# Issuing each 512-column score and maximum product as four with 32 stationary columns

**Profiler page.** How to read it: one execution, slowest core, us unless ns; L and a number is a source line. 1 busy time by engine, 2 the same in 40 slices (tenths; PEclk the granted TensorE clock), 3 DMA queues, 4 the chain that set the end, 5 groups by cost and what they waited for, 6 DMA issues and landing times.

```text
span 623.9 us, 12254 instructions
## 1 busy us (share of the span) xinstructions
PE 544.2 (87%) x3353; PEld 255.5 (41%) x3354; DVE 455.1 (73%) x1069; ACT 398.0 (64%) x662; POOL 262.7 (42%) x534
## 2 busy tenths in 40 slices
PE   3458999959999999999999999999999943999960
PEld 1212223323434344343434334433333233999950
DVE  8568887938788878878887887888786143777750
ACT  2302677737877786777678677767667812788850
POOL 6300322223555436455633644522240433277774
PEclk9855999979999999999999999999999965999995
DMA  6313113831131113112211411131110003121200
GB/s 158 81 57 106 45 52 104 252 105 50 46 90 58 46 41 115 53 49 67 80 42 39 116 54 52 53 98 41 43 55 2 0 18 86 37 70 56 63 35 15
DMA packets 32495, 40.96 MB, mean 66 GB/s; under 512 B 6158, under 2 KB 24769, under 8 KB 32460
## 3 DMA queue, kind: packets, MB, share of 16 engines
q1 hardware_dynamic: 29612, 36.05, 19.1%
q0 software_dynamic: 2272, 4.24, 2.0%
q10 hardware_dynamic: 576, 0.27, 0.1%
HBM read 28.64 MB, written 11.51 MB: 64 GB/s over the span
## 4 chain that ended last, share of the span: by engine, by line
PE 69%; DMA 7%; DVE 7%; issue 6%; POOL 5%; SPq 3%; ACT 2%; POOLq 0%; DVEq 0%; ACTq 0%
PE ps L1224 19%; PE ps L1205 19%; PE ps L1212 16%; DVE negm L709 3%; DMA out<-oT,out_number 2%; PE ps L1242 2%; PE ps L1462 2%; PE ps L1301 2%; PE ps L1231 1%; PE ps L1471 1%; POOL out L613 1%; PE ps L1272 1%; DMA ks<-k_parts 1%; DMA k_parts<-parts 1%; POOL frstd L601 1%
## 5 line engine op out<-in xcount | busy, mean ns | idle before, releaser
L709 DVE TENSOR_REDUCE negm<-ps 128x1 f32<-128x512 f32 x480 | 315.0, 688 | 75.8 <-PE ps L1205 74.1
L1026 ACT ACTIVATE probs<-ps 128x1024 f32<-128x1024 f32 x256 | 252.2, 1021 | 116.5 <-PE ps L1212 115.6
L1205 PE MATMUL ps<-ks,qs 96*128 96x512 bf16 x480 | 184.5, 389 | 12.7 <-DMA qs<-mrow 7.1
L1212 PE MATMUL ps<-qs,ks 96*128 96x512 bf16 x512 | 154.3, 385 | 0.2
L1224 PE MATMUL ps<-probs,vs 128*32 128x512 f32 x1024 | 137.3, 608 | 0.2 <-ACT probs L1026 0.2
L1205 PEld LDWEIGHTS ps<-ks,qs 96*128 96x128 bf16 x480 | 46.2, 98 | 169.7 <-DVE negm L709 141.4
L507 POOL CAST negm_p<-negm 128x16 bf16<-128x16 f32 x32 | 6.2, 195 | 148.1 <-DVE negm L709 121.8
L1212 PEld LDWEIGHTS ps<-qs,ks 96*128 96x128 bf16 x512 | 49.7, 99 | 44.9 <-ACT probs L1026 5.0
L1136 ACT ACTIVATE rest<-ps,probs 128x128 f32<-128x128 f32 x156 | 44.9, 381 | 12.5 <-PE ps L1462 12.3
L613 POOL DMA_INDIRECT out<-oT,out_number x36 | 37.2, 1033 | 15.6 <-issue 11.1
L1462 PE MATMUL ps<-rest,probs 128*128 128x128 f32 x312 | 42.8, 282 | 0.3 <-issue 0.3
(11 more groups left out here) (177 smaller groups left out, 610.9 us busy)
## 6 DMA issues: line engine op xcount, KB each, us to landing
qs<-q_parts SPq DMA_DIRECT2D x96, 96.0 KB
ks<-k_parts SPq DMA_DIRECT2D x32, 288.0 KB
q_parts<-parts SPq DMA_DIRECT2D x32, 96.0 KB, 2.3
k_parts<-parts SPq DMA_DIRECT2D x32, 96.0 KB, 2.4
probs<-routed SPq DMA_DIRECT2D x39, 65.0 KB, 1.8
x_sb<-z SPq DMA_DIRECT2D x8, 256.0 KB, 5.4
w_sb<-w SPq DMA_DIRECT2D x1, 2048.0 KB, 9.6
qs<-mrow SPq DMA_DIRECT2D x96, 4.0 KB
```

The costliest lines, as they stand in the source:

```text
L709: V.tensor_reduce(negm[:, par, qb, j:j + 1], ps[:, 4 + qb % 2, :], AX.X, ALU.max, negate=True)\
L1026: A.activation(probs[:, k:k + 2, :], ps[:, 2 * jp:2 * jp + 2, :], ACT.Exp, scale=SCALE)\
L1205: T.matmul(ps[:, 4 + qb % 2, :], qs[:, g, j, P * qb:P * (qb + 1)], ks[:, g, j, :], start=True, stop=True).then_inc(sm["max_ok"], 1)
L1212: last = T.matmul(ps[:, j, :], ks[:, g, j, P * kc:P * (kc + 1)], qs[:, g, j, :], start=True, stop=True)
```

**Old kernel.**

| | us |
|---|---|
| median of 3 timed runs | 625.6 |
| span of the profiled execution | 623.9 |
| TensorE matmul busy | 544.2 (87%) |
| TensorE weight load busy | 255.5 (41%) |
| VectorE busy | 455.1 (73%) |
| ScalarE busy | 398.0 (64%) |
| share of TensorE in the chain that ended last | 69% |
| of it the maxima, the scores and `pv` | 19%, 16%, 19% |

**Task.**

```python
zn = (z - mu) / jnp.sqrt(var + 1e-05) * ln_w + ln_b
qkv = (zn @ W_qkv + b_qkv).reshape(b, n, 3, H, DH)
scores = jnp.einsum('bhqd,bhkd->bhqk', q, k) * scale      # 8 x 16 x 512 x 512
attn = jax.nn.softmax(scores, axis=-1)
msa = jnp.einsum('bhqk,bhkd->bhqd', attn, v)
out = msa_cat @ W_proj + b_proj
x = _layernorm(x + z + out)
# then: gate, top 1 of 8 experts, gelu FFN (128 -> 512 -> 128), layer norm
```

**Modification.** Each maximum and each score product of 128 stationary columns and 512 moving columns becomes four products of 32 stationary columns and the same 512 moving columns. Each writes its own 32 partitions of the bank. Only the last of four releases the reader. All sizes in memory, the waits, the order of the work and the other matmuls stay.

```diff
@@ maximum_scores, scores
-                T.matmul(ps[:, 4 + qb % 2, :], qs[:, g, j, P * qb:P * (qb + 1)], ks[:, g, j, :],
-                         start=True, stop=True).then_inc(sm["max_ok"], 1)
+                for c in range(QB):
+                    last = T.matmul(ps[HW * c:HW * (c + 1), 4 + qb % 2, :],
+                                    qs[:, g, j, P * qb + HW * c:P * qb + HW * (c + 1)], ks[:, g, j, :],
+                                    start=True, stop=True)
+                last.then_inc(sm["max_ok"], 1)
...
-                last = T.matmul(ps[:, j, :], ks[:, g, j, P * kc:P * (kc + 1)], qs[:, g, j, :],
-                                start=True, stop=True)
+                for c in range(QB):
+                    last = T.matmul(ps[HW * c:HW * (c + 1), j, :],
+                                    ks[:, g, j, P * kc + HW * c:P * kc + HW * (c + 1)], qs[:, g, j, :],
+                                    start=True, stop=True)
@@ the maxima of the first two units
-                        T.matmul(ps[:, n % 6, :], qs[:, v, j, P * qb:P * (qb + 1)], ks[:, v, j, :],
-                                 start=True, stop=True).then_inc(sm["max_ok"], 1)
+                        for c in range(QB):
+                            last = T.matmul(ps[HW * c:HW * (c + 1), n % 6, :],
+                                            qs[:, v, j, P * qb + HW * c:P * qb + HW * (c + 1)], ks[:, v, j, :],
+                                            start=True, stop=True)
+                        last.then_inc(sm["max_ok"], 1)
```

**Forecast.** The prediction took TensorE to bound the kernel in the attention stage. From 625.6 us it added 10 us for stagger and subtracted 5 us for fewer width changes: about 630 us, range 615 to 666.

**Effect.** Change in run time: +0.29%.

The kernel takes 627.88 us (626.87 to 629.8, 20 runs) against 625.97 us (624.64 to 627.54, 20 runs): a ratio of 1.0029, 95% interval 1.002 to 1.0038. It is 1.9 us slower: the interval lies above 1, though the times of the two sets of runs overlap. The profiled execution has a span of 627.1 us, and TensorE's mean granted clock in it is 0.931, against 0.932 before.

The account below looks back on a forecast made before the run.

Parts of the forecast that it names:

- TensorE bounds the attention stage: In the attention stage TensorE is busy 59.86 of 60 us, so any score or maximum cost goes straight into the time.
- Narrow products run four at a time at the pace of a whole one: In scores and maxima, four narrow products run side by side and keep a full-width product's pace, about 0.215 us.
- a loss of 0.01 us per group, 10 us in all: In a steady row of narrow groups, stagger costs 0.01 us per group; 1,024 groups make +10 us.
- The 0.03 us that the estimate came from: In the product with the values, four passes cost about 0.03 us more than one; a third was taken per group.
- Each change of width costs about 0.1 us: At each change between wide and narrow, about 0.1 us; a sequence in the middle has 38 before and 38 after.
- a maximum before narrow work: A whole maximum before or after narrow work was taken to need 0.32 us instead of 0.215.
- The first sequence and the last two gain 5 us: Fewer width changes, some 30 in the first sequence and 8 in each of the last two, gain about 5 us together.
- The sum, 625.6 + 10 - 5 or about 630 us: Whole kernel: 625.6 us plus 10 for stagger minus 5 for fewer width changes, about 630 us; chance of slower 0.58.
- The rival on the other side: Narrow groups follow each other without stagger, the 10 us vanish, about 620 us; chance of faster 0.3, none for it alone.
- The tail above: With three times more loads and matmuls, TensorE's issue falls behind by 0.04 us a group, about 665 us; no chance given.

**Why it came out 1.9 us slower, and where the prediction failed.**

The main cause: the change makes no product cheaper or dearer; it moves the places where TensorE changes between stationary widths. At each change of width the weight load of the incoming product is no longer made under the product before it. Before the change, the narrow products with the values and the 12-column rows of the maxima stood among whole scores and paid, and so did the maxima behind them. Afterwards the rows and ten of a sequence's sixteen products with the values pay nothing (the other six stand behind a wide product), and the wide products of other stages (transposes, projections, queries and keys), which now stand among narrow scores, pay instead, and most of them pay more. In the chain of a sequence in the middle, wide products got 2.9 us dearer and narrow ones about 2.1 us cheaper, and the sequence grew from 55.25 to 56.10 us.

The prices in the traces follow the incoming product. A maximum or a pair of scores pays 0.11 us more (recorded weight load 0.094 to 0.097 us), four transposes 0.15 us (load 0.140), a float32 projection or query and key product 0.20 us (load about 0.190), the product with the values 0.14 us (load 0.109). The product ahead of a change pays nothing: in the kernel before, the maximum just ahead of a product with the values takes 0.22 us, as among scores. In the chain of a sequence in the middle, the product with the values got cheaper by 1.41 us, the rows by 0.53, the maxima by 0.10 and the scores by 0.02, and wide work got dearer by 2.91. That is the measured difference, +0.85 us. The maxima come out nearly even because 13 of them now pay behind a wide product, where 14 had paid behind a product with the values. Over the kernel, the start and the first sequence, which has few wide products, got 3.84 us shorter, the second sequence 1.83 us longer (0.8 of it is gain that the wait for its loads took back), the third to sixth 3.34 us longer together and the last two 0.61 us: +1.94 us by the end of attention.

The prediction, point by point:

- TensorE bounds the attention stage, so its pace is the time: right. It is busy 59.86 of 60 us both before and after.
- Narrow products run four at a time at the pace of a whole one: right. But a loss of 0.01 us per group, 10 us in all, was added for stagger. This is the step that failed: it measured 0. Eight narrow scores take 0.43 us as two whole ones did, eight narrow passes with the values take 0.86 us, twice 0.43. The 0.03 us that the estimate came from was read between the first four and the second four passes of a product with the values that stood behind a wide product; behind a narrow maximum the second four start 0.43 us after the first, with nothing left over. It was a part of the price of the change, read as a price of narrow work.
- Each change of width costs about 0.1 us, and a sequence in the middle has as many before as after, so it nets to nothing: half right, and the second step that failed. The count holds up, but the price is not one number. Incoming wide float32 products cost 0.15 to 0.20 us, and so each sequence in the middle loses about 0.8 us. The prediction also let a maximum before narrow work pay; only the one behind it does.
- The first sequence and the last two gain 5 us: too much. The first gained 3.8 us together with the maxima ahead of it, and about 0.8 us of that was given back in the wait for the second sequence's loads. The last two lost 0.6 us instead of gaining 1.6.
- The sum, 625.6 + 10 - 5 or about 630 us, had two errors of opposite sign, +10 us for stagger that is not there and the missing loss in the middle. It gave a change of +4.4 us where 1.9 was measured, and the right side by luck: without the stagger it stands at about 621 us, on the other side.
- The rival on the other side, narrow groups that follow each other with no stagger and about 620 us: the condition came true and the time did not, since that sum, too, has nothing for the dearer wide products.
- The tail above, TensorE's issue falling behind by 0.04 us a group and about 665 us (1,024 groups make 41 us, so 662 without the stagger and 671 with it): it did not fall behind. Eight narrow scores with their eight loads keep 0.43 us.

What shows the cause, and not only fits it: with the scores narrow and the maxima whole, half of the added instructions and four more changes in each of a unit's four key chunks, the kernel took 668.0 us. With two products of 64 columns, a third of the added instructions, and both the products with the values and the wide products paying, it took 654.9 us. With the projection, query, key and value products narrow too, more instructions and fewer changes, it took 617.5 us. With narrow products only in the first sequence it took 623.4 us. A price per added instruction would have put the first two of these between the kernel before and the full change, and the third above it. Against the 627.9 us of the full change they are 40 and 27 us slower and 10 us faster.

The Trainium skill, page "TensorEngine Tiling (Array Packing)", section "Tiling Modes", says that changing the tiling mode, and not just the tile, drains TensorE. The traces agree as far as they show it: 0.11 to 0.20 us at a change, nothing at a change of tile. They do not tell apart whether the engine waits until it is empty or only makes no load ahead; what they show is that the load starts late and that, over the four prices above, the price grows with its length.

The same page, in "Restrictions and Gotchas", says that column tiling excludes the fast weight load. No run here shows a cost of it: the four loads of 32 columns are recorded at about 0.095 us each, lie within 0.10 us together, and hide under 0.215 us of streaming.

**What to carry to other kernels.**

Count TensorE's changes of stationary width in issue order before choosing a tile width, and price each with the weight load of the product that comes in. Splitting a product into narrow ones gains nothing by itself; it pays where it makes neighbours alike, and it loses where it leaves one odd kind between others. A price read next to a boundary is not the price inside a row: before multiplying by a thousand, look for the same instruction in a row of its own kind.

**What the runs showed of the hardware that was not expected.**

- Four products of 32 columns keep the pace of one whole product exactly, 0.215 us for 512 bf16 columns at full clock, with eight records (four loads and four matmuls) in that time.
- A product with 12 stationary columns counts as 32 wide: between narrow maxima its four cost no change (0.66 us for maximum, four such products and maximum, where three times 0.22 is 0.66). They are even recorded in between the narrow matmuls of one maximum (0.10 and 0.06 us pieces in the chain).
- 64 and 32 columns do not mix freely: among 64-column maxima and scores the 32-column product with the values takes 0.99 us, as among whole ones, against 0.86 among 32-column ones.
- Slack takes back part of whatever is added or removed: a wait of 0.70 us per sequence for VectorE vanished when 7.0 us of changes were added to each, and four waits of about 0.1 us came back when 2.2 us were removed.
